# The inverse roots of all norms by VectorE (integer guess and Newton steps) in place of GpSimd's power

### What is the reference?

```python
def _layernorm(x, axis=-1, eps=1e-05):
    m = jnp.mean(x, axis=axis, keepdims=True)
    v = jnp.var(x, axis=axis, keepdims=True)
    return (x - m) / jnp.sqrt(v + eps)
def _rmsnorm(x, w):
    return x * jax.lax.rsqrt(jnp.mean(x * x, axis=-1, keepdims=True) + EPS) * w
...
    dt, Bm, Cm = jnp.split(u @ Wx.T, [R, R + N], axis=-1)
    dt, Bm, Cm = _rmsnorm(dt, dt_ln_w), _rmsnorm(Bm, b_ln_w), _rmsnorm(Cm, c_ln_w)
    delta = jax.nn.softplus(dt @ Wdt.T + dt_bias)
    # per token: state = exp(delta * A) * state + delta * u * B;  y = C . state
...
    x = x + 0.5 * ffn(_layernorm(x))
    x = x + mamba(_layernorm(x))
    x = x + 0.5 * ffn(_layernorm(x))
```

### What was edited?

GpSimd's `norm_rstd` and its power for the RMS norms go, and with them the constant tile. VectorE computes each inverse root itself, in eleven steps that each wait for the one before by a semaphore: a shift of the bits, the first guess by integer arithmetic, and three Newton steps of three operations. VectorE also makes the shift. The additions of epsilon to both columns become one operation, and `negmean` goes.

```diff
-            def norm_rstd(stage):
-                m = STAGES.index(stage)
-                g.wait_ge(var_s, TT * (m + 1))
-                nc.gpsimd.tensor_tensor(rstd, var, neghalf[:, 0:TT], ALU.pow).then_inc(rstd_s, 1)
-                g.wait_ge(rstd_s, m + 1)
-                nc.gpsimd.tensor_tensor(shift, negmean, rstd, ALU.mult).then_inc(shift_s, 1)
...
-                g.wait_ge(ms_s, 3 * (c + 1))
-                if c:
-                    g.wait_ge(sn_s, 3 * TT * c)
-                nc.gpsimd.tensor_tensor(rms[:], ms[:], neghalf[:, :].rearrange("p (a b) -> p a b", a=3), ALU.pow).then_inc(rms_s, 1)
...
+            def inverse_root(out_, value, t, done):
+                def step():
+                    rooted[0] += 1
+                    dve.wait_ge(root_s, rooted[0])
+                step()
+                nc.vector.tensor_scalar(t.bitcast(I32), value.bitcast(I32), 1, None, ALU.arith_shift_right).then_inc(root_s, 1)
+                step()
+                nc.vector.tensor_scalar(out_.bitcast(I32), t.bitcast(I32), -1.0, float(0x5F3759DF), ALU.mult, ALU.add).then_inc(root_s, 1)
+                for i in range(3):
+                    step()
+                    nc.vector.tensor_tensor(t, out_, out_, ALU.mult).then_inc(root_s, 1)
+                    step()
+                    nc.vector.scalar_tensor_tensor(t, t, -0.5, value, ALU.mult, ALU.mult).then_inc(root_s, 1)
+                    step()
+                    nc.vector.scalar_tensor_tensor(out_, t, 1.5, out_, ALU.add, ALU.mult).then_inc(done if i == 2 else root_s, 1)
...
-                for tt in range(TT):
-                    nc.vector.tensor_scalar(negmean[:, tt:tt + 1], mv[:, tt, 0:1], -1.0, None, ALU.mult)
-                    nc.vector.tensor_scalar(var[:, tt:tt + 1], mv[:, tt, 1:2], LN_EPS, None, ALU.add).then_inc(var_s, 1)
+                nc.vector.tensor_scalar(var, mv[:, :, 1], LN_EPS, None, ALU.add).then_inc(root_s, 1)
+                inverse_root(rstd, var, root[:, 0:TT], rstd_s)
+                dve.wait_ge(rstd_s, m + 1)
+                nc.vector.scalar_tensor_tensor(shift, mv[:, :, 0], -1.0, rstd, ALU.mult, ALU.mult).then_inc(shift_s, 1)
...
-                for tt in range(TT):
-                    nc.vector.tensor_scalar(ms[:, 0, tt:tt + 1], ms[:, 0, tt:tt + 1], 0.25 / R, RMS_EPS, ALU.mult, ALU.add).then_inc(ms_s, 1)
+                nc.vector.tensor_scalar(ms[:, 0, :], ms[:, 0, :], 0.25 / R, RMS_EPS, ALU.mult, ALU.add).then_inc(root_s, 1)
+                dve.wait_ge(ms_s, c + 1)
+                inverse_root(rms[:, :, :].rearrange("p a b -> p (a b)"), ms[:, :, :].rearrange("p a b -> p (a b)"), root[:], rms_s)
                 parts(min(max(tail - 2, 0), 2))
                 x_low(*nxt)
```

More of the change, by code:

```diff
@@ L196, in macaron_kernel @@
         lnw_sb = sb("lnw_sb", [P, SSM])
-        neghalf = sb("neghalf", [P, 3 * TT])
         x = sb("x", [P, XS, TT, H])
@@ L201, in macaron_kernel @@
         mv = sb("mv", [P, TT, 2])
-        ln = sb("ln", [P, 4, TT])
-        var, rstd, negmean, shift = (ln[:, i, :] for i in range(4))
+        ln = sb("ln", [P, 3, TT])
+        var, rstd, shift = (ln[:, i, :] for i in range(3))
+        root = sb("root", [P, 3 * TT])
         xn = sb("xn", [P, TT, H])
@@ L257, in macaron_kernel @@
         id0_s, const_s = sem("ident_cleared"), sem("consts_made")
-        stats_s, mv_s, var_s, rstd_s, shift_s, xn_s, tr_s = (sem(n) for n in ("ln_stats", "ln_mv", "ln_var", "ln_rstd", "ln_shift", "ln_xn", "ln_transposed"))
+        stats_s, mv_s, root_s, rstd_s, shift_s, xn_s, tr_s = (sem(n) for n in ("ln_stats", "ln_mv", "inverse_root_step", "ln_rstd", "ln_shift", "ln_xn", "ln_transposed"))
         xhi_s, xlo_s = sem("xT_hi"), sem("xT_lo")
@@ L380, in _ @@
                                     pattern=[[-1, P]], channel_multiplier=1).then_inc(const_s, 1)
-            nc.gpsimd.memset(neghalf[:], -0.5).then_inc(const_s, 1)
-            g.wait_ge(const_s, 2)
-            def norm_rstd(stage):
-                m = STAGES.index(stage)
-                g.wait_ge(var_s, TT * (m + 1))
-                nc.gpsimd.tensor_tensor(rstd, var, neghalf[:, 0:TT], ALU.pow).then_inc(rstd_s, 1)
-                g.wait_ge(rstd_s, m + 1)
-                nc.gpsimd.tensor_tensor(shift, negmean, rstd, ALU.mult).then_inc(shift_s, 1)
             weighed, summed, opened = [0], [0], [0]
@@ L445, in ffn @@
                 before, tiles = PLAN[stage]
-                if stage not in PREPARED:
-                    norm_rstd(stage)
                 if stage == STAGES[0]:
@@ L461, in ffn @@
                     duos(tiles[n])
-                    if n == 0 and nxt:
-                        norm_rstd(nxt)
                     if OPENS.get(stage) == "tiles" and n < TURNS:
@@ L476, in mamba @@
                 before, tiles, behind = PLAN["m", c]
-                if ("m", c) not in PREPARED:
-                    norm_rstd(("m", c))
                 duos(before)
@@ L481, in mamba @@
                     duos(tiles[j])
-                    if j == NORM_AT:
-                        norm_rstd(nxt)
-                g.wait_ge(ms_s, 3 * (c + 1))
-                if c:
-                    g.wait_ge(sn_s, 3 * TT * c)
-                nc.gpsimd.tensor_tensor(rms[:], ms[:], neghalf[:, :].rearrange("p (a b) -> p a b", a=3), ALU.pow).then_inc(rms_s, 1)
                 for n in behind:
@@ L492, in out @@
                 before, tiles = PLAN["g", c]
-                if ("g", c) not in PREPARED:
-                    norm_rstd(("g", c))
                 duos(before)
@@ L589, in ffn @@
                 if f == 0:
-                    act.wait_ge(const_s, 2)
+                    act.wait_ge(const_s, 1)
                     act.wait_ge(tapw_s, 16)
@@ L785, in _ @@
         def _(dve):
+            rooted = [0]
+            def inverse_root(out_, value, t, done):
[13 more added lines that the diff above has]
+                    nc.vector.scalar_tensor_tensor(out_, t, 1.5, out_, ALU.add, ALU.mult).then_inc(done if i == 2 else root_s, 1)
             def norm(stage):
@@ L1257, in out @@
                     ins.then_inc(used_s, 1)
-            pe.wait_ge(const_s, 2)
+            pe.wait_ge(const_s, 1)
             schedule(ffn, mamba, out)
```

### Where does the old version spend its time?

One profiled execution on the slowest core, in us unless ns is written; L12 is line 12 of the kernel. 1 busy time (PEld: TensorE's weight loads), 2 busy tenths in 40 slices (PEclk: granted clock), 3 DMA queues, 4 the chain that ended last, 5 costly groups with the idle time before them and its releaser, 6 DMA issues. The chain is left out here.

```text
span 1008.4 us, 12715 instructions
## 1 busy us (share of the span) xinstructions
PE 828.9 (82%) x4296; PEld 574.3 (57%) x4296; DVE 723.4 (72%) x1298; ACT 424.5 (42%) x1018; POOL 675.5 (67%) x450
## 2 busy tenths in 40 slices
PE   3897779959699778859976799686899768999798
PEld 2665656637566445746644466475566446666565
DVE  5862629968569989777989699785499987962222
ACT  5421654336564435564443344364544434421100
POOL 3220029978679999958999699795599996940000
PEclk9998889969799989978999899777799888999799
DMA  9984220105110225410114201032101240004000
GB/s 310 330 277 170 82 85 1 43 11 167 34 39 4 61 80 163 115 44 1 42 69 130 69 26 43 26 88 55 59 26 43 84 147 1 1 7 141 1 1 21
DMA packets 45378, 78.02 MB, mean 77 GB/s; under 512 B 4449, under 2 KB 19041, under 8 KB 45313
## 3 DMA queue, kind: packets, MB, share of 16 engines
q1 hardware_dynamic: 40704, 60.43, 19.6%
q10 hardware_dynamic: 4608, 16.78, 4.9%
HBM read 72.87 MB, written 4.33 MB: 77 GB/s over the span
## 5 line engine op out<-in xcount | busy, mean ns | idle before, releaser
L404 POOL TENSOR_TENSOR scanbuf<-u,scanbuf 128x1024 f32<-128x1024 f32 x128 | 301.6, 2357 | 67.2 <-DVE st L837 46.4
L561 ACT ACTIVATE dA<-delta,a_sb 128x256 f32<-128x256 f32 x512 | 222.1, 469 | 228.7 <-DVE st L837 225.4
L1126 PE MATMUL acc<-wd,hT_f 128*128 128x512 f32 x448 | 222.3, 624 | 26.2 <-issue 13.1
L1112 PE MATMUL gu<-xT_f,wg 128*128 128x256 f16 x1344 | 179.8, 288 | 34.3 <-DVE xT_f L814 21.2
L1112 PEld LDWEIGHTS gu<-xT_f,wg 128*128 128x128 f16 x1344 | 137.2, 103 | 112.7 <-issue 69.1
L837 DVE TENSOR_TENSOR_SCAN st<-dA,carry,scanbuf 128x256 f32<-128x256 f32 x256 | 177.2, 742 | 28.4 <-POOL scanbuf L404 14.0
L837 DVE TENSOR_TENSOR_SCAN st<-dA,scanbuf 128x256 f32<-128x256 f32 x256 | 161.2, 682 | 48.7 <-ACT dA L561 25.5
L415 POOL TENSOR_TENSOR scanbuf<-scanbuf 128x512 f32<-128x512 f32 x128 | 162.5, 1270 | 18.5 <-DVE scanbuf L850 18.5
L1112 PE MATMUL gu<-xT_f,wu 128*128 128x256 f16 x1344 | 172.7, 280 | 0.0
L422 POOL TENSOR_TENSOR y<-y,scanbuf 128x512 f32<-128x512 f32 x128 | 162.3, 1268 | 10.9
L850 DVE TENSOR_TENSOR scanbuf<-st,scanbuf 128x1024 f32<-128x1024 f32 x128 | 156.7, 1224 | 5.1
(11 more groups left out here) (83 smaller groups left out, 665.9 us busy)
## 6 DMA issues: line engine op xcount, KB each, us to landing
stream<-in_wstream SPq DMA_DIRECT2D x96, 256.0 KB, 2.7
scanbuf<-bc_scratch ACTq DMA_DIRECT2D x32, 512.0 KB, 4.8
stream<-diag_scratch SPq DMA_DIRECT2D x24, 256.0 KB, 2.6
scanbuf<-in_gate_q SPq DMA_DIRECT2D x6, 512.0 KB, 5.6
scanbuf<-in_gate_s SPq DMA_DIRECT2D x6, 512.0 KB, 6.7
scanbuf<-in_up_q SPq DMA_DIRECT2D x6, 512.0 KB, 7.2
scanbuf<-in_up_s SPq DMA_DIRECT2D x6, 512.0 KB, 8.2
y<-in_down_q SPq DMA_DIRECT2D x12, 256.0 KB, 4.1
```

The lines of the kernel that those rows point to most:

```text
L404: nc.gpsimd.tensor_tensor(wbuf[:, 2 * h:2 * h + 2, :, :], u2[:, c % 2, 2 * jj:2 * jj + 2, :].unsqueeze(2).to_broadcast([P, 2, QN, T]), bcr ...
L561: ins = nc.scalar.activation(dA[s][:, i, :], delta2[:, c % 2, 2 * jj + s, :], ACT.Exp, scale=a_sb[:, p, 2 * jj + s, QN * h + i:QN * h + i ...
L1112: ins = nc.tensor.matmul(gu[s][:, which, :], w[:, a, k, bass.ds(it * 256 + s * P, P)], xT16[:, b, k, :], start=(k == 0 and a == b), stop=( ...
L1126: ins = nc.tensor.matmul(acc[tt][:, :], hT[:, s, tt * P:(tt + 1) * P], tile(wd, it * 2 + s), start=starts, stop=ends)
```

### What were the times without the change?

| | before |
|---|---|
| median of three runs | 1012.21 us |
| profiled execution, time | 1010.13 us |
| profiled execution, span | 1008.4 us |
| TensorE busy | 828.9 us (82%) |
| VectorE busy | 723.4 us (72%), 1298 instructions |
| GpSimd busy | 675.5 us (67%), 450 instructions |
| ScalarE busy | 424.5 us (42%) |
| ScalarE idle ahead of L513 (norm applied), until GpSimd's L389 | 71.4 us, 11 times |
| GpSimd idle ahead of L487 (RMS roots), until VectorE's L1022 | 27.8 us, 4 times |

### What did the forecast say?

It took VectorE to have the least slack as VectorE, GpSimd and ScalarE pass the scan's pieces mid-span; costs of 14.5 us less savings of 11.6 made some 3 us slower: 1015 us, range 1003 to 1025.

### Did it help?

Change in run time: +3.0%.

The kernel takes 1040.99 us after the change (median of four runs, 1039.8 to 1042.15) against 1010.92 us before: a ratio of 1.0295, 95% interval 1.0276 to 1.0314. It is 30 us slower.

A forecast was written before the change was run, and what follows sets the result against it.

The forecast's parts named there:

- Each dependent step 0.18 us, 2.0 us more per norm: VectorE's root chain: a dependent step costs about 0.18 us, so 2.0 us more for each of 16 norms.
- Thirteen steps are 2.35 us at every norm: VectorE in each layer norm: thirteen dependent steps take 2.35 us in place of 0.33.
- Norms inside out stages save 1.6 us each and inside mamba stages 1.8: Two norms inside out stages and three inside mamba stages escape GpSimd's queue of scan work, together saving 8.6 us.
- Norms inside feed-forward stages behind a mamba stage cost nothing: In feed-forward stages following a mamba stage, the longer norm is free, since VectorE waits 4.92 us there anyway.
- Five norms on a bare path cost 0.9 each: Where GpSimd is free, the way to ScalarE grows from 1.49 to 2.4 us: five norms cost 4.5 us together.
- Four RMS roots cost 8 us: The four RMS roots moved to VectorE add about 2.0 us each, 8 us together.
- GpSimd, relieved, gives back 3 us: GpSimd, rid of its roots and of waiting for their inputs, gives back perhaps 3 us.

### Why was the prediction wrong?

The main cause of the 30 us: the root became thirteen dependent VectorE operations, and those that began beside one of GpSimd's scan instructions were held until it ended (operations with two inputs in SBUF, and operations with one input on 128x2). A norm keeps VectorE for 2.6 to 6.7 us after its statistics, where it was 0.4, and ScalarE, which waits for the norm in front of its other work, got it later than by way of GpSimd at 11 of the 12 norms that do not open an out stage.

The two costs were taken away one at a time and together. With a chain of the same thirteen steps that cannot be held (only the first column is computed, by steps that multiply by constants) the kernel took 1020.0 us in place of 1041.0: the holds cost 18 to 19 us when the 2 to 3 us of shorter steps are taken off. With the nine Newton steps left out and the holds left in it took 1014.1, 27 us less, so the chain's length cost still more. With both taken away it took 996.2, 15 us below the kernel before. So costs of about 45 us stand against a saving of about 15. That the saving comes from the shorter way to ScalarE is read from the traces (last row below); no run separates it from the rest of the change. TensorE's clock is not the cause: its mean granted clock fell from 0.912 to 0.897, but its busy time grew by 1.9 us only.

Two sums from the timelines of each trace show where the time went; the rows without Newton steps or with one column leave that part of the root out. Both start at the end of a norm's statistics: VectorE's time until its last operation of the norm, over 16 norms, and ScalarE's delay until it applies the norm, over 12 (without the four norms of the out stages, which are ready long before they are used):

| kernel | VectorE, us | ScalarE's delay, us | time, us |
|---|---|---|---|
| before | 5.9 | 36.5 | 1010.9 |
| after | 64.4 | 48.2 | 1041.0 |
| after, RMS roots back on GpSimd | 64.1 | 47.9 | 1039.0 |
| before, with VectorE's chain beside it, unused | 60.7 | 35.7 | 1026.0 |
| after, no Newton steps | 38.1 | 30.3 | 1014.1 |
| after, one column, a per-partition operand in ten steps, no holds | 48.9 | 37.8 | 1032.9 |
| after, same length, no holds | 39.1 | 30.4 | 1020.0 |
| after, one column, no Newton steps, no holds | 13.0 | 12.3 | 996.2 |

With VectorE's chain beside GpSimd's root, VectorE had 55 us more and ScalarE's delay was as before; that cost 14 us (1026.0), a quarter. From there to the change with the RMS roots back, the delay grew by 12 us with VectorE's time nearly the same; that cost 13 us (1039.0). The change pays both, 14 and 13, and 2 for the RMS roots, which is within the uncertainty. These prices do not carry over to every run: for the three with one column they would give about 989, 1013 and 1023 us, where 996, 1020 and 1033 were measured. That the delay is what makes those 13 us is read from the sums; no run changed it quite alone.

Point by point:

- *Each dependent step 0.18 us, 2.0 us more per norm.* Free steps follow by 0.20, and a norm where GpSimd is idle grew by 2.2 us. This size was right, for such norms.
- *Thirteen steps are 2.35 us at every norm.* This is the step that failed. It took the duration from operations on 128x1 and carried it to 128x2. Those are held behind GpSimd, in the mean 1.5 us per norm, 23.4 us in all. With the holds alone taken away the kernel took 1020.0 us, 5 us above the forecast of 1015 where the change lies 26 above it. That it comes so near is partly luck, since the misses below have both signs. The rows that were read could not show the holds, since no step of this kind on 128x2 ran in a layer norm before.
- *Norms inside out stages save 1.6 us each and inside mamba stages 1.8, because the root no longer queues behind GpSimd's scan work.* The stall behind the queue was real, but the chain still waited for GpSimd, now inside VectorE. In the first out stage the norm took 6.0 us to reach ScalarE before and 6.8 after, in the third mamba stage 4.3 and 5.1. With the holds and the Newton steps gone, it took 0.91 at both, and the kernel came to 996 us: there was a saving to be had, and the chain spent it.
- *Norms inside feed-forward stages behind a mamba stage cost nothing, since VectorE waits 4.92 us there anyway.* That wait stands behind the norm in a loop: ScalarE makes decays, waits for VectorE's scan, then makes the softplus; TensorE's next matmuls began 0.10 us after the softplus in both traces, and ScalarE's tanh, for which VectorE waits, comes behind them. The scan started 4.5 us after the statistics in place of 2.0, and the loop moved with it. The wait shrank by 1.4 us only, and these are TensorE's: from the start of those matmuls to the tanh it took 7.47 us before and 6.10 after. Its granted clock there was 0.50 and then 0.56 for the first 6.1 us before (the 1.2 GHz level for nearly all of it), and 0.54 for the first 3.3 us and then 1.00 (2.4 GHz) after; it had idled 5.92 and 7.07 us. So the wait took up nothing of the longer norm.
- *Five norms on a bare path cost 0.9 each.* 1.1 to 1.2 where GpSimd was idle, and 1.2 to 2.6 at the three behind a busy GpSimd. The norms in the sum add up to 14 of the 16; the first norm and the one inside the first mamba stage reached ScalarE 1.1 us later too.
- *Four RMS roots cost 8 us.* Putting them back on GpSimd gave 2 us, with overlapping intervals.
- *GpSimd, relieved, gives back 3 us.* No run shows that it gave anything: its wait for the scan grew from 46.4 to 98.9 us, so it was not the bound.

The Trainium skill, page "SBUF — State Buffer", section "Who interferes with whom", says that VectorE contends with GpSimd in a two-port mode, and with a GpSimd instruction that reads SBUF also when it has two inputs in SBUF itself, and that the later one fully blocks until the other's instruction is done. The trace agrees for the scan's instructions: the first step of the norm in the first out stage, begun 0.07 us after a GpSimd instruction of 2.34 us, took 2.30 and ended with it. It does not agree for GpSimd's power on 128x2: with VectorE's chain beside GpSimd's root, 43 steps with two inputs in SBUF began while that power ran (0.71 us), and all took 0.16 us. The Trainium skill, page "VectorE: DVE Perf Modes", section "Mode 2×_2P", asks for an outermost non-unit dimension that is even (or odd and equal on both sides) for the two-port mode of that name. The 128x2 steps were held and the 128x1 steps never were; which mode the engine took no run here shows.

### What carries over to other kernels?

A tiny VectorE operation on data in SBUF can take as long as the GpSimd instruction beside it; before moving work off a busy GpSimd onto VectorE, count each new operation that will begin beside such an instruction at up to that instruction's length, not at its own, or give it a form that the trace shows to run free. Count the length of a dependent chain at every place: here nine steps of 0.2 us in 16 norms, 28 us of VectorE time, cost 27 us. Ask also who waits for the result: the same chain cost 14 us when no engine waited for it and 13 more when ScalarE did. And a wait counts as slack only if it doesn't itself hang on the engine that is to use it.

### What did the runs show of the hardware?

- A tensor_scalar on 128x2 (float or integer) took 0.169 us with GpSimd idle and up to 2.30 us beside a GpSimd tensor_tensor; on 128x1, with constants alone, it took 0.153 to 0.156 us whether or not GpSimd ran. A tensor_tensor with both inputs in SBUF on 128x2 took 0.160 to 1.18 us. A scalar_tensor_tensor with two SBUF inputs was never held in the changed kernel, where GpSimd had run dry by then; with GpSimd's own root kept beside the chain six were held, for up to 1.15 us, and without Newton steps six, for up to 1.19.
- Beside GpSimd's power on 128x2 (0.71 us) no such step was held, of 52 that began while it ran (43 of them with two inputs in SBUF).
- A tensor_scalar whose second operand is one value per partition took 214 ns on 128x1, where constants alone took 153 to 154.
- Dependent VectorE operations on two columns follow each other by 0.20 us, of which about 0.03 to 0.04 lies between the end of one and the start of the next.
